# A graph network's messages: the turned one-hots made by a three-operand comparison with a one in PSUM

### What is the reference?

```python
row, col = src, dst                      # per edge: source and destination node
m_in = concatenate([x[row], x[col], edge_attr], axis=-1)     # 128 features each
h = relu(m_in @ msg_w1 + msg_b1)
messages = h @ msg_w2 + msg_b2
summed = segment_sum(messages, col)      # sum over the edges of each destination
aggregated = summed / maximum(counts, 1.0)
updated = relu(concatenate([x, aggregated]) @ upd_w1 + upd_b1) @ upd_w2 + upd_b2
return x + updated
```

### What does the change do?

The comparison of L1700 had two operands: the 1,024 destination numbers in SBUF (int32), compared for equality with one number for each partition. Now it has a third one: the result of the comparison is multiplied by a one, which is read, spread over all 1,024 elements, from one column of PSUM. The column lies beside the row of numbers that L1684 reads, and is filled once before the first group. The output is the same bfloat16 one-hot in SBUF.

```diff
-        ps_iota = ps_t[:, 0:P]
+        ps_iota, ps_one = ps_t[:, 0:P], ps_t[:, P:P + 1]
...
                 with dve.Fori(*w.of(s)) as n:
                     q = dve.snap(qvisit, min_val=0, max_val=1 << 20)
                     dve.wait_ge(q_added, q + 1)
-                    dve.tensor_scalar(onehot_t[:, bass.ds(q % 2, 1), :],
-                                      dtb[s % 2].rearrange("p (a e) -> p a e", a=1),
-                                      con[:, bass.ds(n + C_NODE, 1)], None, ALU.is_equal).then_inc(hot_t, 1)
+                    dve.scalar_tensor_tensor(onehot_t[:, bass.ds(q % 2, 1), :],
+                                             dtb[s % 2].rearrange("p (a e) -> p a e", a=1),
+                                             con[:, bass.ds(n + C_NODE, 1)],
+                                             ps_one.rearrange("p (a e) -> p a e", a=1).broadcast_to([P, 1, GE]),
+                                             ALU.is_equal, ALU.mult).then_inc(hot_t, 1)
                     dve.reg_add(qvisit, qvisit, 1)
...
             link(dve.tensor_copy(ps_iota, con[:, C_IOTA:C_IOTA + P]))
+            link(dve.memset(ps_one, 1.0))
```

### Where does the old version spend its time?

How to read it: one execution, slowest core, us unless ns; L and a number is a source line. 1 busy time by engine, 2 the same in 40 slices (tenths; PEclk the granted TensorE clock), 3 DMA queues, 4 the chain that set the end, 5 groups by cost and what they waited for, 6 DMA issues and landing times.

```text
span 2761.7 us, 71891 instructions
## 1 busy us (share of the span) xinstructions
PE 2292.0 (83%) x21578; PEld 1984.7 (72%) x21579; DVE 1393.9 (50%) x4711; ACT 646.4 (23%) x1306; POOL 1685.6 (61%) x1810
## 2 busy tenths in 40 slices
PE   2489988899887999997999996888887787878786
PEld 2346766677676888886888885777777777777775
DVE  8577877787752333332333333444454444444443
ACT  1156666676530001010111111111111111111110
POOL 2024444544436777756677766777777777777774
PEclk8699999999998999998999998998999998999998
DMA  4234344434455667665777666555555554555552
GB/s 128 82 111 157 124 138 154 151 117 157 153 173 196 223 239 242 237 204 189 245 245 235 230 226 210 160 158 157 163 172 153 160 169 143 171 158 172 152 162 83
DMA packets 253825, 476.52 MB, mean 173 GB/s; under 512 B 126846, under 2 KB 191756, under 8 KB 247147
## 3 DMA queue, kind: packets, MB, share of 16 engines
q1 hardware_dynamic: 172506, 325.70, 34.2%
q0 software_dynamic: 68400, 142.83, 18.8%
q10 hardware_dynamic: 12768, 6.42, 0.8%
HBM read 384.85 MB, written 89.95 MB: 172 GB/s over the span
## 4 chain that ended last, share of the span: by engine, by line
PE 29%; issue 17%; POOL 17%; DMA 16%; DVE 13%; DVEq 4%; ACT 1%; SPq 1%; ACTq 0%; POOLq 0%
PE ps_h L684 14%; POOL rows_g L659 12%; DMA own<-parts_dram,idxg 8%; POOL own L615 5%; DMA rows_g<-table,idx 4%; DMA idx<-src_c 3%; DVE own L1437 2%; PE ps_t L684 2%; DVE own L1449 2%; PE ps_b L988 2%; PE ps_x L988 2%; PE ps_x L684 2%; PE ps_h L960 1%; DVEq L411 1%; PE ps_b L684 1%
## 5 line engine op out<-in xcount | busy, mean ns | idle before, releaser
L615 POOL DMA_INDIRECT own<-parts_dram,idxg x816 | 784.8, 962 | 554.2 <-PE ps_h L684 304.1
L659 POOL DMA_INDIRECT rows_g<-table,idx x832 | 805.1, 968 | 263.5 <-issue 245.1
L684 PE MATMUL ps_h<-ring,tab 128*128 128x256 bf16 (+2 forms) x7497 | 928.9, 274 | 4.3 <-issue 2.2
L684 PEld LDWEIGHTS ps_h<-ring,tab 128*128 128x128 bf16 (+1 forms) x7497 | 719.6, 100 | 135.4 <-issue 17.3
L960 PE MATMUL ps_h<-onehot,tab 128*128 x2432 | 324.7, 295 | 74.8 <-issue 56.1
L960 PEld LDWEIGHTS ps_h<-onehot,tab 128*128 128x128 f32 x2432 | 306.5, 207 | 81.2 <-issue 80.1
L1211 ACT ACTIVATE tab<-rows_g 128x1024 f32<-128x1024 f32 x104 | 109.9, 1057 | 951.1 <-DVE rows_g L1709 937.2
L684 PE MATMUL ps_h<-onehot,own 128*128 128x128 bf16 x2448 | 191.3, 221 | 75.3 <-DMA own<-parts_dram,idxg 66.8
L1449 DVE TENSOR_SCALAR own<-iota,rows_g 128x392 bf16<-128x392 f16 x792 | 213.7, 324 | 62.1 <-issue 34.8
L684 PEld LDWEIGHTS ps_h<-onehot,own 128*128 128x128 bf16 x2448 | 162.4, 98 | 85.6 <-issue 48.8
L1684 DVE SCALAR_TENSOR_TENSOR onehot<-ps_t,con,dst_f 128x1024 f32 x152 | 194.2, 1278 | 8.4 <-issue 7.7
(11 more groups left out here) (203 smaller groups left out, 2666.0 us busy)
## 6 DMA issues: line engine op xcount, KB each, us to landing
ring<-adj_dram SPq DMA_DIRECT2D x32, 3136.0 KB
tab<-edge_t SPq DMA_DIRECT2D x104, 512.0 KB
tab<-dst_g SPq DMA_DIRECT2D x104, 512.0 KB
adj_dram<-ring SPq DMA_DIRECT2D x16, 3136.0 KB, 11.1
rows_g<-table,idx POOLq DMA_INDIRECT x832
own<-parts_dram,idxg POOLq DMA_INDIRECT x816
small<-xt_dram SPq DMA_DIRECT2D x48, 192.0 KB
parts_dram<-tab SPq DMA_DIRECT2D x96, 96.0 KB
```

The lines of the kernel that those rows point to most:

```text
L615: pool.indirect_dma_start(rows3[:, s.slot(i), :], None, parts_dram[s.layer % 2], bass.IndirectOffsetOnAxis(ap=idxg[:, s.odd, i:i + 1], axi ...
L659: pool.indirect_dma_start(rows_g[:, s, k, :], None, table, bass.IndirectOffsetOnAxis(ap=idx[:, s, k:k + 1], axis=0),).then_inc(gathered[s] ...
L684: return nc.tensor.matmul(at, lhs, rhs, start=start, stop=stop, skip_group_check=True)
```

### What were the times without the change?

| | |
|---|---|
| time, median of 3 runs | 2765.26 us (2764.11 to 2768.93) |
| the profiled execution's own time | 2763.45 us |
| span of its profile | 2761.7 us |
| PE matmul busy | 2292.0 us, 83% |
| PE weight loads busy (overlapping) | 1984.7 us, 72% |
| POOL busy | 1685.6 us, 61% |
| DVE busy | 1393.9 us, 50% |
| ACT busy | 646.4 us, 23% |
| in the message stage, 1900 to 2100 us: PE, POOL, DVE, ACT busy | 163.0, 152.1, 94.9, 23.0 of 200 us |

### What happened to the run time?

The edit saved 0.75% of the run time.

With the change the kernel takes 2745.68 us (median of 6 runs, 2741.97 to 2751.10), the kernel before in the same comparison 2766.26 us (2764.11 to 2768.93). The ratio is 0.9925, with a 95% interval of 0.9912 to 0.9938: the change is faster by 0.75%, or 20.6 us. The profiled execution of the changed kernel took 2745.53 us, its span is 2743.7 us. The granted TensorE clock is the same in both profiles (0.933 before, 0.934 after, as shares of full speed), so it has no part in this.

What follows compares the result with a forecast made beforehand. The prediction took POOL's gathers to bound the message stage: 17 us saved on stretched gathers, less 4 us of new waits for lists of sources, left a gain of 13 us, so 2752 us, range 2745 to 2764.

Steps and rivals of the forecast that it cites:

- POOL sets the pace: Message stage: POOL's 832 gathers, busy 805.1 of about 1058 us, set the pace, with hardly any true waits left.
- L1700, the making of the turned one-hot, is what stretches them: Gathers on POOL: one begun just after DVE's L1700 takes 1.43 us instead of 0.94.
- the new form is like L1684: DVE's L1700: the new form would run like three-operand L1684, 1.28 us instead of 0.745, and let gathers pass.
- The price for DVE, 81 us: DVE in the message stage: 0.53 us more, 152 times, which DVE, busy for less than half, can hold.
- the 4 us that were taken off for true waits: POOL's lists of sources: in 22 groups later one-hots and faster POOL make true waits of 0.2 us each.
- the 22 waits of before: POOL's waits for the list of sources, besides the long one of 10.2 us: no longer than the fixed gap.
- 17 of the 19.7 us over the median: POOL's gathers: 19.7 us less busy if all took the median; 17 go, as other DVE operations may stretch some.
- the strongest way to a slower kernel: Message stage: 22 groups each pay 1.06 us for two visits, 23 us against 17, about 2771 us; chance of slower 0.07.

### Why was the prediction right?

The main cause: the old two-operand comparison held up POOL's indirect gathers, which set the pace of the message stage, and the new form doesn't. The 832 gathers are busy for 786.2 us instead of 805.1, and the stretch from the first to the last of them is 19.0 us shorter; the kernel as a whole gained 20.6 us (17 to 24 by the interval of the ratio). The forecast was 2752 us with a range of 2745 to 2764, for this reason; the measured 2745.68 lies only 0.7 us above the lower end, and two of the six executions are below it. So the mechanism was right, and the range held by little.

Point by point:

- That POOL sets the pace was right. Its gathers follow each other with a gap of 0.30 us before and after the change, and in all seven kernels measured the stretch from the first gather to the last is the time that the gathers are busy plus 252.3 or 252.4 us: each microsecond off a gather is one off the stage. With the new form's one put into SBUF the gathers were busy for 830.7 us and the kernel became slower by 0.64%, so the time follows in the other direction too.
- That L1700, the making of the turned one-hot, is what stretches them was right: gathers beside it had 17.3 us of excess over their median before; after, one gather has 0.9, and that lies beside an operation of the update.
- The reason given, that the new form is like L1684 (the making of the other one-hot), "which reads PSUM" and let a gather pass in one pair of rows, was true but not the whole of it. The old two-operand form with its compared number read from PSUM took 0.770 us and left the gathers at 805.8 us. A two-operand form on SBUF alone, brought to the slow pace of 1.27 us by a sum that it also writes, gave the whole gain: 2743.01 us against 2761.59. And with the new three-operand form's one in SBUF, at the same slow pace, the kernel took 2784.87 us against 2765.76. So a gather is held by the quick form (0.745 us for 1,024 elements), or by a second operand of 1,024 elements out of SBUF; one operand from SBUF in a slow form held none of 232 gathers beside it. In the change, PSUM serves as the place of a second operand that isn't in SBUF. Whether it is the quick form's pace or its operation that holds, no run separates.
- The Trainium skill has this as a rule, in SBUF — State Buffer, section "Who interferes with whom": DVE and GpSimd share a pair of SBUF ports, a DVE instruction with at most one SBUF input outside the two-port modes doesn't contend, one in such a mode does, and so does one with two SBUF inputs against a GpSimd instruction that reads SBUF. The Trainium skill, VectorE: DVE Perf Modes, section "Mode 2×_2P — use both read ports for one tensor", says that the two-port mode reads the two halves of one tensor from SBUF at once. The traces here agree in all seven kernels, from 786.2 to 830.7 us of gathers, if a gather, which takes its list of sources from SBUF, counts as an instruction that reads SBUF; the ports themselves no trace shows.
- The price for DVE, 81 us, was 76.4, and it cost nothing, as forecast: with the new comparison made twice, 193.6 us more of DVE, the kernel still took 2743.48 us, since DVE then waited for gathered rows for 55.3 us in place of 205.9.
- The step that was mis-sized is the 4 us that were taken off for true waits for the list of sources. They measured nothing: apart from the one long wait at the start (11.3 us, 10.2 before), the 29 other waits put down to that list after the change are 0.31 us on the mean, the fixed gap, and with one-hots another 1.27 us later they still were. The prediction itself had read the 22 waits of before as no longer than the gap. A wait of the length of the gap, named after a load, meant only that the load had come last, not that POOL stood still for it.
- The other term, 17 of the 19.7 us over the median, was right: the 17.3 us beside the comparison went. That the gathers' busy time fell by 18.9 us and not by 17.3 was luck: the excess beside the update's product, 2.7 us before, was 1.1 after, and in the other kernels measured it lay anywhere between nothing and 2.0. These 1.6 and the 4 are most of the 6 us by which the likeliest time, 2752 us, was above the measured one.

That leaves the strongest way to a slower kernel, 23 us of lost time if in 22 groups POOL had waited for two later one-hots in full. It had no part, for the same reason as the 4 us.

### What carries over to other kernels?

Where POOL issues the transfers that set the pace, compare the mean of its instructions with their median, and lay the long ones over DVE's timeline: a DVE instruction with slack that meets them may be worth making slower. It is the form that counts, not the busy time or PSUM as such: here one operand from SBUF in a slow form passed, and the quick form and the one with two operands from SBUF held. Trying the slow form by writing an extra sum is a small edit that tells this apart before anything is moved into PSUM.

### What did the runs show of the hardware?

- A gather can be held at two points. In the kernel before, 73 of the 97 stretched gathers beside a comparison end 0.80 to 0.83 us after a comparison's end: one comparison ends at 2238.25 us (2237.51 + 0.74) and its gather at 2239.07 (2237.64 + 1.43). The other 24 end 0.12 to 0.16 us after a comparison's end, and this comparison started behind the gather (27 of the 73, which stand between two comparisons, show this too). With the new form's one in SBUF all 84 stretched gathers end 0.81 or 0.82 us after the comparison, as 2230.87 against 2230.05 in the pair shown for that run, and none shows the later point. Since a free gather takes 0.944 us, the first point would lie about 0.12 us after its start and the second about 0.12 to 0.16 before its end; this is an estimate from these pairs. The quick form holds at both, two operands from SBUF only at the first. A gather of the kernel before that is held at the second point (1.17 us, ended 0.12 us after the comparison):

```profile
2003.61 1.17 POOL L659 DMA_INDIRECT rows_g<-table,idx  x1 [0.30 <-issue]
2003.91 0.76 DVE L1700 TENSOR_SCALAR tab<-tab,con 128x1024 int32 x1 [1.39 <-issue]
```

- The excess grew faster than the length of what holds: 17.3 us beside the quick comparison of 0.745 us, 45.4 beside the one of 1.27 with its one in SBUF, a factor of 2.6 for a length of 1.7. It did not come from more meetings: 84 gathers are stretched in place of 97, but each by 0.54 us on the mean in place of 0.18. The expectation for the one in SBUF reckoned with the length alone; what sets the mean was not tested.
- It works the other way round as well, but little: beside the gathers 35 of the 152 quick comparisons of the kernel before took over 20 ns more than their median of 745, by 3.9 us in all, the longest 997 ns. The slow forms that let gathers pass stayed within 1268 to 1283 ns.
